# Rounding the feed-forward activations by VectorE's integer writes, with bias additions and filler matmuls moved

## What was changed

- The second norm's operation writes its result as 32-bit integers (`xr`), so that the write rounds; the buffer `xn2` and the operation `round_x` go.
- In the hidden layer GpSimd's five operations and ScalarE's one (multiply, add the constant) go. VectorE's first operation reads the gelu, multiplies, takes the minimum and writes 16-bit integers (`hhi`); its second clips from below and writes bf16 as before.
- GpSimd's bias additions wait for all three tiles of `xq`.
- The matmuls on zeros: eight behind the projection become three there, three behind the third tile's variance and three behind the first tile's `xr`. Those in the output layer go.

```diff
--- before.py
+++ after.py
@@ -9,7 +9,7 @@
 import concourse.bass as bass
 from concourse import mybir
 
-F32, BF16, I32 = mybir.dt.float32, mybir.dt.bfloat16, mybir.dt.int32
+F32, BF16, I32, I16 = mybir.dt.float32, mybir.dt.bfloat16, mybir.dt.int32, mybir.dt.int16
 ALU = mybir.AluOpType
 ACT = mybir.ActivationFunctionType
 AX = mybir.AxisListType
@@ -27,7 +27,7 @@
 PIECE = HID // 2
 
 
-BUSY = {"start": 9, "rows": 1, "one-hot": 2, "patches": 2, "norm": 4, "first scores": 5, "scores": 2, "second norm": 8, "hidden": 1}
+BUSY = {"start": 9, "rows": 1, "one-hot": 2, "patches": 2, "norm": 4, "first scores": 5, "scores": 2, "second norm": 3}
 
 
 ROWS, ROWLEN = 256, CH * IMG * IMG // 256
@@ -154,7 +154,7 @@
         early = probs[:, 13:34].rearrange("p u n -> p (u n)").bitcast(BF16)
         rowbc = early[:, 0:NBLK * 128]
         onehot = early[:, NBLK * 128:3 * NBLK * 128].rearrange("p (k n) -> p k n", k=HALVES)
-        gelus, rounded = probs[:, 0:MH], probs[:, MH:2 * MH]
+        gelus = probs[:, 0:MH]
 
         ctxT = sb("ctxT", [128, 2, S])
         wo = sb("wo", [128, 2, D])
@@ -175,10 +175,10 @@
         w1q, w2q = sb("w1q", [DC, 2, HID], BF16), sb("w2q", [128, MH, D], BF16)
         h2, resid2 = sb("h2", [128, T, D]), sb("resid2", [128, T, D])
         stats2, meanvar2, rstd2 = sb("stats2", [128, T, 6]), sb("meanvar2", [128, T, 2]), sb("rstd2", [128, T])
-        xn2, xr, xq = sb("xn2", [128, T, D]), sb("xr", [128, T, D], BF16), sb("xq", [128, T, D], BF16)
+        xr, xq = sb("xr", [128, T, D], I32), sb("xq", [128, T, D], BF16)
         xqT = sb("xqT", [DC, 2, S], BF16)
         table_probe = sb("table_probe", [1, 1])
-        hhi, hq = sb("hhi", [128, MH, S], BF16), sb("hq", [128, MH, S], BF16)
+        hhi, hq = sb("hhi", [128, MH, S], I16), sb("hq", [128, MH, S], BF16)
         scaled, result = sb("scaled", [128, T, D]), sb("result", [128, T, D])
 
         recrow = nc.dram_tensor("recrow", (1, HID + D), F32, kind="Internal").ap()
@@ -233,10 +233,9 @@
         pv_done, ctx_in, last_done, last_in, out_in = sem("pv_done"), sem("ctx_in"), sem("last_done"), sem("last_in"), sem("out_in")
         w_chain, wq_in = sem("w_chain"), sem("wq_in")
         stats2_in, mean2_in, var2_in, rstd2_in = sem("stats2_in"), sem("mean2_in"), sem("var2_in"), sem("rstd2_in")
-        h2_in, xn2_in, xr_in, xq_in, resid2_in = (sem("h2_in"), sem("xn2_in"), sem("xr_in"), sem("xq_in"),
-                                                  sem("resid2_in"))
+        h2_in, xr_in, xq_in, resid2_in = sem("h2_in"), sem("xr_in"), sem("xq_in"), sem("resid2_in")
         turned_in, xqT_in, hid_in, gelu_in = sem("turned_in"), sem("xqT_in"), sem("hid_in"), sem("gelu_in")
-        rounded_in, last_rounded_in, hhi_in, hq_in = sem("rounded_in"), sem("last_rounded_in"), sem("hhi_in"), sem("hq_in")
+        hhi_in, hq_in = sem("hhi_in"), sem("hq_in")
         ffn_in, scaled_in, result_in, stored = sem("ffn_in"), sem("scaled_in"), [sem(f"result_in{k}") for k in range(len(PARTS))], sem("stored")
 
         block = ctx.enter_context(nc.Block())
@@ -341,12 +340,10 @@
                 pool.wait_ge(h2_in, t + 1)
                 nc.gpsimd.tensor_tensor(out=resid2[:, t], in0=h2[:, t], in1=b2row, op=ALU.add).then_inc(resid2_in, 1)
 
+            pool.wait_ge(xq_in, T)
             for t in range(T):
                 add_bias2(t)
-            for m in range(MH - 1):
-                pool.wait_ge(gelu_in, m + 1)
-                nc.gpsimd.tensor_scalar(rounded[:, m], gelus[:, m], invs[:, 0:1], ROUND, ALU.mult, ALU.add).then_inc(rounded_in, 1)
-            pool.wait_ge(resid2_in, 1)
+            pool.wait_ge(resid2_in, T)
             pool.wait_ge(scaled_in, 1)
             nc.gpsimd.tensor_tensor(out=result[:, PARTS[0]], in0=scaled[:, PARTS[0]], in1=resid2[:, PARTS[0]], op=ALU.add).then_inc(result_in[0], 1)
 
@@ -441,9 +438,6 @@
                 act.wait_ge(hid_in, m + 1)
                 nc.scalar.activation(gelus[:, m], PS[:, HID_BANK[m], 0:S], ACT.Gelu, bias=b1col[:, m:m + 1],
                                      scale=scale1[:, m:m + 1]).then_inc(gelu_in, 1)
-
-            act.wait_ge(gelu_in, MH)
-            nc.scalar.activation(rounded[:, MH - 1], gelus[:, MH - 1], ACT.Copy, bias=ROUND, scale=invs[:, 0:1]).then_inc(last_rounded_in, 1)
 
         @block.vector
         def _(dve):
@@ -674,11 +668,7 @@
             def normalise2(t):
                 dve.wait_ge(rstd2_in, t + 1)
                 dve.wait_ge(h2_in, t + 1)
-                nc.vector.tensor_scalar(xn2[:, t], h2[:, t], meanvar2[:, t, 0:1], rstd2[:, t:t + 1], ALU.subtract, ALU.mult).then_inc(xn2_in, 1)
-
-            def round_x(t):
-                dve.wait_ge(xn2_in, t + 1)
-                nc.vector.tensor_scalar(xr[:, t], xn2[:, t], ROUND, ROUND, ALU.add, ALU.subtract).then_inc(xr_in, 1)
+                nc.vector.tensor_scalar(xr[:, t], h2[:, t], meanvar2[:, t, 0:1], rstd2[:, t:t + 1], ALU.subtract, ALU.mult).then_inc(xr_in, 1)
 
             def clip_x(t):
                 dve.wait_ge(xr_in, t + 1)
@@ -695,11 +685,8 @@
             scale_variance(2)
             normalise2(0)
             normalise2(1)
-            round_x(0)
+            clip_x(0)
             normalise2(2)
-            clip_x(0)
-            round_x(1)
-            round_x(2)
             clip_x(1)
             clip_x(2)
 
@@ -707,11 +694,8 @@
             nc.vector.tensor_copy(xqT[:, :, 128 * (T - 1):128 * T], turned(T - 1)).then_inc(xqT_in, 1)
 
             def round_hidden(m):
-                if m == MH - 1:
-                    dve.wait_ge(last_rounded_in, 1)
-                else:
-                    dve.wait_ge(rounded_in, m + 1)
-                nc.vector.tensor_scalar(hhi[:, m], rounded[:, m], ROUND, top2[:], ALU.subtract, ALU.min).then_inc(hhi_in, 1)
+                dve.wait_ge(gelu_in, m + 1)
+                nc.vector.tensor_scalar(hhi[:, m], gelus[:, m], invs[:, 0:1], top2[:], ALU.mult, ALU.min).then_inc(hhi_in, 1)
 
             def clip_hidden(m):
                 dve.wait_ge(hhi_in, m + 1)
@@ -1007,6 +991,10 @@
                 last_context(n)
             project(1)
             stay_busy("second norm", 5)
+            pe.wait_ge(var2_in, T)
+            stay_busy("second norm", 5)
+            pe.wait_ge(xr_in, 1)
+            stay_busy("second norm", 5)
 
             for t in range(T):
                 pe.wait_ge(ident_in, 1)
@@ -1028,10 +1016,6 @@
 
             pe.wait_ge(h2_in, T)
             for m in range(MH):
-                if 0 < m < MH - 1:
-
-                    pe.wait_ge(gelu_in, 2)
-                    stay_busy("hidden", HID_BANK[1])
                 pe.wait_ge(hq_in, m + 1)
                 for t in (2, 0, 1):
                     done = mm(PS[:, OUT[t], 0:D], hq[:, m, 128 * t:128 * (t + 1)], w2q[:, m, :], start=(m == 0), stop=(m == MH - 1))
```

## The computation

```python
def _quant_act(x, alpha_a):
    a = alpha_a.mean()
    return round_pass(jnp.clip(x / a, QN, QP))      # QN, QP = -8, 7
...
# h: 384 x 192, w1: 768 x 192, w2: 192 x 768
h = h + attention(layernorm(h))
x0 = layernorm(h)
xq = _quant_act(x0, alpha_a1)
x1 = einsum('bsd,hd->bsh', xq, wq1) * alpha_w1 * alpha_a1.mean() + b1
x1 = clip(gelu(x1, approximate=False), -10.0, 10.0)
hq = _quant_act(x1, alpha_a2)
x2 = einsum('bsh,dh->bsd', hq, wq2) * alpha_w2 * alpha_a2.mean() + b2
return h + x2
```

## Where the time went without the edit

| | |
|---|---|
| median of 3 runs | 77.26 us (77.23 to 77.61) |
| profiled execution, its own time | 77.28 us |
| span of the slowest core in it | 75.5 us (cores: 73.2 to 75.5 us) |
| busy: PE, DVE, ACT, POOL | 85%, 68%, 54%, 40% of the span |
| chain that ended last, whole span | PE 68%, DVE 17%, ACT 6%, POOL 2% |

### Its profile

How to read it: one execution, slowest core, us unless ns; L and a number is a source line. 1 busy time by engine, 2 the same in 40 slices (tenths; PEclk the granted TensorE clock), 3 DMA queues, 4 the chain that set the end, 5 groups by cost and what they waited for, 6 DMA issues and landing times.

```text
span 75.5 us, 1778 instructions; the slowest of 8 cores (73.2 to 75.5 us)
## 1 busy us (share of the span) xinstructions
PE 64.3 (85%) x679; PEld 37.8 (50%) x679; DVE 51.5 (68%) x152; ACT 40.6 (54%) x111; POOL 29.8 (40%) x58
## 2 busy tenths in 40 slices
PE   5997699999999999999999999999999527449800
PEld 2356588999558986535223323215877124126500
DVE  3347958998547035976999977799438981698250
ACT  6017980212330534998879998849983115980000
POOL 4900000143005003399395999791111950960030
PEclk9999999999999999999999999999999999995697
DMA  0598930000000295820000000000000000000013
GB/s 6 65 253 197 243 92 13 0 9 0 4 0 9 46 305 184 289 115 4 0 9 0 0 0 0 4 0 0 0 9 0 0 0 0 0 0 0 0 46 110
DMA packets 2266, 3.80 MB, mean 50 GB/s; under 512 B 448, under 2 KB 1738, under 8 KB 2258
## 3 DMA queue, kind: packets, MB, share of 16 engines
q1 hardware_dynamic: 2066, 3.25, 15.8%
q0 software_dynamic: 192, 0.44, 2.5%
HBM read 3.39 MB, written 0.30 MB: 49 GB/s over the span
## 4 chain that ended last, share of the span: by engine, by line
PE 68%; DVE 17%; ACT 6%; POOL 2%; issue 2%; DVEq 0%
PE PS L781 14%; PE PS L953 11%; PE PS L761 8%; PE PS L865 8%; DVE negmax L605 4%; ACT probs L358 4%; PE PS L1037 3%; PE PS L871 3%; PE PS L975 3%; DVE hhi L714 3%; PE PS L746 2%; PE PS L961 2%; PE PS L987 2%; ACT probs L415 2%; DVE w1q L637 2%
## 5 line engine op out<-in xcount | busy, mean ns | idle before, releaser
L415 ACT ACTIVATE probs<-PS,negmax 128x384 f32<-128x384 f32 x36 | 20.6, 591 | 4.0 <-DVE negmax L605 3.7
L605 DVE TENSOR_REDUCE negmax<-PS 128x1 f32<-128x384 f32 x36 | 18.4, 544 | 4.0 <-PE PS L953 3.8
L781 PE MATMUL PS<-const-float32-0.0 128*128 128x512 bf16 x49 | 16.2, 448 | 0.8 <-PEq L1135 0.8
L953 PE MATMUL PS<-qh,kh 32*128 32x384 f32 (+1 forms) x72 | 10.8, 530 | 0.3
L781 PEld LDWEIGHTS PS<-const-float32-0.0 128*128 128x128 bf16 x49 | 4.7, 111 | 8.6 <-issue 6.9
L415 ACT ACTIVATION_READ_ACCUMULATOR probs<-PS,negmax 128x1 f32 x36 | 7.7, 213 | 0.0
L358 ACT CAST probs<-PS 128x1024 bf16<-128x1024 f32 (+1 forms) x6 | 5.1, 924 | 3.9 <-PE PS L746 3.9
L761 PEld LDWEIGHTS PS<-tabparts,probs 128*128 128x128 bf16 x252 | 6.8, 96 | 0.3
L761 PE MATMUL PS<-tabparts,probs 128*128 128x48 bf16 x252 | 7.0, 183 | 0.0
L283 POOL TENSOR_TENSOR rstd<-vareps,minushalf 128x1 f32<-128x1 f32 x6 | 3.3, 562 | 9.3 <-DVE vareps L537 6.6
L953 PEld LDWEIGHTS PS<-qh,kh 32*128 32x128 f32 (+1 forms) x72 | 3.9, 183 | 5.5 <-ACT probs L415 3.9
(11 more groups left out here) (134 smaller groups left out, 100.3 us busy)
## 6 DMA issues: line engine op xcount, KB each, us to landing
w1f<-in_w1f SPq DMA_DIRECT2D x1, 576.0 KB, 4.6
w2f<-in_w2f SPq DMA_DIRECT2D x1, 576.0 KB, 7.4
wqkv<-in_wqkv SPq DMA_DIRECT2D x1, 528.0 KB
raw<-recrow SPq DMA_DIRECT2D x1, 288.0 KB, 6.3
scl<-in_scl SPq DMA_DIRECT2D x1, 202.0 KB, 6.5
w2T<-in_w2T POOLq DMA_DIRECT2D x1, 192.0 KB, 4.1
wo<-in_wo SPq DMA_DIRECT2D x1, 192.0 KB, 7.4
out<-result SPq DMA_DIRECT2D x1, 192.0 KB, 2.2
```

The costliest lines, as they stand in the source:

```text
L415: nc.scalar.activation(probs[:, u], PS[:, SCORE_BANK[u % RING], 0:S], ACT.Exp, bias=negmax[:, u:u + 1], accum_out=sums[:, u:u + 1]).then_i ...
L605: nc.vector.tensor_reduce(out=negmax[:, u:u + 1], in_=PS[:, SCORE_BANK[u % RING], 0:S], axis=AX.X, op=ALU.max, negate=True).then_inc(max_i ...
L781: mm(PS[:, bank, :], zero.broadcast_to([128, 128]), zero.broadcast_to([128, 512]), start=True, stop=True)
L953: mm(PS[:, SCORE_BANK[u % RING], 0:S], kh[rows, g, keys], qh[rows, g // 2, :], start=True, stop=True).then_inc(scores_in, 1)
```

## A guess before measuring

The prediction took one chain of waits behind the attention (second norm, hidden layer, output layer) to bound the kernel's end. Savings of 1.2 + 1.7 = 2.9 us off 77.26 gave about 74.4 us, range 73.5 to 75.6 us.

## Measured

The kernel now needs 5.3% less time.

| | before | after |
|---|---|---|
| median | 77.25 us | 73.16 us |
| ratio of the times, 95% interval | | 0.9465 (0.9422 to 0.9507) |
| profiled execution, its own time | 77.28 us | 73.14 us |
| span of the slowest core in it | 75.5 us | 71.3 us (cores: 70.0 to 71.3 us) |

The kernel became 4.1 us faster. The forecast was 74.4 us with 73.5 us as the lower end of its range, so the direction was right and the size too small. Medians are taken over all executions of a kernel, while the ratios leave out those in a slower state, among them one of the changed kernel (75.80 us) and one of the kernel with the norm's constant put back (77.92 us).

A forecast was written before the change was run, and what follows sets the result against it.

The forecast's parts named there:

- Norm: Second norm: six VectorE operations instead of nine, bias additions waiting behind them; ends near 60.8 us, 1.2 us saved.
- Hidden and output layer: First gelu's end to last output matmul: VectorE sets the pace, 7.2 us becomes 5.2 to 5.8 us, saving 1.4 to 2.0 us.
- hq from 16-bit integers: Hidden layer: hq might read 16-bit integers as slowly as f32, 0.41 us instead of 0.31 us, making 5.8 us.
- The last output matmuls: End of the output layer: 0.66 us of matmuls, as in the last block before.
- GpSimd and VectorE stretch each other: Chain behind the attention: VectorE's operations stretch when both run; hhi 0.70 us beside GpSimd's rounding, 0.41 us alone.
- "A low clock costs little here": Hidden and output layer: one block's matmuls fit under VectorE's pair (0.72 us), so a low clock costs little.
- The other side: Integer operations take 0.70 us, 7.2 becomes 8.9 us; half clock in hidden matmuls adds 1.7 us: 79.5 us; slower, chance 0.03.
- The zeros: Second norm: paced zero matmuls through by 60.4 us, before the transposes that matter; no term for zeros in the sum.

## Review

### Why the prediction was too small

**The main cause of the 4.1 us.** The change takes GpSimd out of the hidden layer's chain and off VectorE's back. In the hidden layer the rounding by VectorE's write of integers saves 1.46 us up to the last hq: with GpSimd's rounding alone put back, this stage took 6.67 us again instead of 5.21 us, and the kernel 74.6 us instead of 73.2 us. In the norm 1.41 us are saved: with the bias additions alone put back beside VectorE it took 1.02 us more, with the three rounding operations alone 0.33 us more. The last 1.2 us lie between the last hq and the last output matmul (1.66 us before, 0.50 us after, medians of the cores): in the slowest core of the kernel before, TensorE stood idle from 65 to 67 us, its clock fell to 1.2 GHz, and there one zero and three output matmuls take 0.91 us a block, longer than the 0.55 us of VectorE's pair. In five other cores of the kernel before, the clock had fallen earlier, in the hidden matmuls. With GpSimd's rounding put back the wait of 1.9 us ahead of the output matmuls was back in all eight cores, and the clock fell again in the output layer, to 0.50.

How the 1.46 us divide between GpSimd's own step on the chain and the stretching of VectorE's operations beside it was not separated. The trace with GpSimd's rounding put back says only that both are large: GpSimd's first operation puts 0.6 us on the chain, and three hhi and one hq beside GpSimd take 2.6 us of it, where at their later pace (0.33 and 0.23 us) they would take 1.2 us.

Point by point:

- **Norm, 1.2 us forecast, 1.41 us measured.** Right in mechanism, and nearly in size. The forecast gave each xq 0.3 us for reading integers; it measured 0.25 us and, where another followed, took 0.17 us of the chain. The forecast also let the paced zeros end by 60.4 us; they ended at 60.56 us, together with the last xq, which cost 0.03 us at most (from the first inverse root to the first hidden matmul 3.27 us with them, 3.24 us with eight in a row).
- **Hidden and output layer, 1.4 to 2.0 us forecast (1.7 us in the sum), 2.8 us measured: the step that failed.** The forecast let VectorE set the pace, which is what happened, and then added up the durations in the records: five hhi of 0.41 us and six hq of 0.31 us, 3.9 us, or 4.5 us with a slow hq. These eleven operations took 3.2 us (63.28 to 66.48 us). The records of neighbouring VectorE operations overlap by about 0.1 us, so a pair takes 0.62 us though its records last 0.48 and 0.32 us. The trace of the kernel before showed it: the hhi of two consecutive blocks started at 68.16 and 68.71 us, 0.55 us apart, where the forecast took 0.72 us for a pair. Of the 1.1 us by which this stage beat 1.7 us, 0.7 us are this overlap, 0.3 us the allowance for a slow hq, and 0.1 us the last matmuls. With the pair put next to each other, so that each hq waits for the hhi right ahead of it, a pair took 0.74 us and the kernel 73.6 us. The Trainium skill, Perfetto Trace Analysis, section Optimizing Scalar/DVE Operations, says that the data-access overhead of an operation shows in the profile at about twice what keeps the engine busy, since the half that waits for the write's acknowledgement overlaps with the next instruction. The trace agrees in direction, 0.80 us of records in 0.62 us; that the acknowledgement is what overlaps was not isolated here.
- **hq from 16-bit integers.** The fear that it would run at 0.41 us was wrong: 0.32 us, against 0.31 us from bf16 before. The hhi that writes 16-bit integers did become longer than the one that wrote bf16, 0.48 against 0.41 us, and it costs 0.39 us of the chain against 0.33 us. It also reads a second operand from memory (invs) in place of a constant; which of the two makes it longer was not separated.
- **The last output matmuls.** The forecast took 0.66 us, from a block at the low clock. On the slowest core the clock stayed full, and it was 0.52 us.
- **GpSimd and VectorE stretch each other.** Right, and it is a large part of the gain: with the bias additions put back beside it, the second norm's third xr took 0.56 us of the chain, against 0.29 us from its start to the next operation's without them; with GpSimd's rounding put back, an hhi took 0.70 us of the chain beside it and 0.33 us behind it. The Trainium skill, SBUF — State Buffer, section Who interferes with whom, gives a mechanism: tensor_scalar can enter the modes that use both VectorE ports, when its operands meet their conditions, and whichever engine issues first then holds the shared pair for the whole instruction. The stretched operations are tensor_scalar; that it is the port was not isolated here.
- **"A low clock costs little here", since one block's matmuls fit under VectorE's pair.** The time did not put this to the test, as the slowest core of the changed kernel kept the full clock. Three other cores (2, 6 and 7) ended at the low one: the last hq was not later, the last output matmul came 0.96 us behind it instead of 0.50 us, and the result was 0.34 us later. So the step held up to the last block and left out what that block costs.
- **The other side** (operations on integers at 0.70 us, and the clock at half in the hidden matmuls, for an estimated 1.7 us). Nothing of it came: no operation on integers took 0.70 us, and in none of the eight cores did the clock fall in the hidden matmuls. The 1.7 us were given without the rows behind them, and the kernel before speaks against them: in the five cores whose clock fell there, the last hq came at most 0.5 us later. Eleven operations at 0.70 us with the stage's other terms make 9.0 us, where the forecast has 8.9 us.
- **The zeros.** They were rightly given no gain of their own. Put back in the output layer alone they cost nothing (73.14 us), and all eight cores then kept the full clock there, where three lost it without them; eight in a row in the norm were as good for the time as nine paced (73.05 us). In the output layer they cost only at the low clock: with GpSimd's rounding and the zeros both put back, the cores whose clock fell finished 1.3 to 1.8 us behind the last hq, those whose clock held 0.49 us.

What stays open: why the store landed later in the kernel with the early additions (0.6 us of its time), and what decides, from core to core, whether the clock falls after the wait.

### What to carry to other kernels

Where one engine paces a stage, count from start to start of its operations in the trace, not by the sum of their records, and order them so that none needs the one right ahead of it; here that is 0.62 against 0.74 us a pair. Before an elementwise step is handed to GpSimd, look at what VectorE does at that time: moving GpSimd's work behind VectorE's saved 1.0 us in the norm, and taking it out of the hidden layer 1.5 us, its own step on the chain and the stretching of VectorE's operations together. And matmuls on zeros that are free at the full clock turn into the limit once it has fallen. Here the gain came with the wait ahead of them gone; once it was, the same zeros cost no time (73.14 against 73.16 us) and kept the clock in all eight cores.

### What the runs showed of the hardware

- In the norm the write of 32-bit integers by VectorE's tensor_scalar comes at the price of an ordinary write: xr to int32 takes 0.38 us where xn to f32 takes 0.38 us (in the kernel with the constant put back in the norm). In the hidden layer the hhi that writes 16-bit integers takes 0.48 us, the one that writes bf16 0.41 us, with the second operand from memory as a possible reason.
- A VectorE operation that waits for the one right ahead of it starts 0.02 to 0.03 us behind that one's record; one that waits for an older result starts about 0.09 us before the record ends.
- Of eight cores that run the same program, six lost TensorE's full clock behind a wait of about 2 us and two kept it, in one execution; from the last hq to the last output matmul the cores then differed by up to 1.3 us.
